# A fused attention and table-lookup kernel: another order of the first loads and of ScalarE's work in a head's slot, and three shorter forms

### What is the reference?

```python
x = x + attention(layernorm(x), Wq, bq, Wk, bk, Wv, bv, Wo, bo)   # x (4, 512, 1024), 32 heads of 32, causal
x = x + lookup_layer(layernorm(x), qweight, lut4, lut8, bias)
# lookup_layer: y_l = x @ dequant(qweight, lut4, 4).T, y_h = x @ dequant(qweight, lut8, 8).T
#               y = where(norm(x) > 64, y_h, y_l) + bias
```

### Which lines change?

Five things change. The first loads are ordered: the tiles x0 and x1 are issued first, and the next loads each behind the arrival of an earlier one; VectorE takes statistics of tile 2 only behind the low parts of tiles 0 and 1, and GpSimd makes the low part of chunk 0 behind the normalization of two tiles and that of chunk 1 behind all four. In a slot, ScalarE's `split_hi` stands between the copy into the stack and the exponential instead of at the slot's end, and so does the leaf j=2, one slot later than before. The turned scores leave out the 128 masked columns of two tiles, which makes two products of 256 and two of 128 columns, lying one behind the other. The exponential is one instruction of 768. The maxima are turned by a float32r product with the identity instead of a float32 transposition.

```diff
+PRODUCTS = ((0, 0, 0), (2, 0, 2 * P), (1, P, 4 * P), (3, P, 5 * P))
@@ sync
-            sp.dma_start(x_in[0], x[0:P, :]).then_inc(x_loaded[0], 16)
-
+            def load_x(t):
+                sp.dma_start(x_in[t], x[t * P:(t + 1) * P, :]).then_inc(x_loaded[t], 16)
+
+            load_x(0)
+            load_x(1)
+
+            sp.wait_ge(x_loaded[0], 16)
+            load_w(0)
+            sp.wait_ge(x_loaded[1], 16)
+            load_x(2)
+            sp.dma_start(bias[:, :, :], bias_cols).then_inc(small_loaded, 16)
+            sp.wait_ge(w_loaded[0], 16)
+            load_x(3)
             sp.dma_start(probs[0][0:ROWS - ROW_MASK, :], rows).then_inc(rows_loaded, 16)
-            for t in range(1, TILES):
-                sp.dma_start(x_in[t], x[t * P:(t + 1) * P, :]).then_inc(x_loaded[t], 16)
-                if t == 1:
-                    load_w(0)
+            sp.wait_ge(x_loaded[2], 16)
             load_w(1)
-            sp.dma_start(bias[:, :, :], bias_cols).then_inc(small_loaded, 16)
@@ gpsimd
             for t in range(TILES):
-                if t >= OWN:
-                    split_lo(pool, t - OWN)
+                if t == OWN:
+
+                    pool.wait_ge(xn_done, OWN)
+                    split_lo(pool, 0)
                 pool.wait_ge(stats_done, t + 1)
                 rstd(ln_mv[:, t:t + 1, 1], [ln_rs[:, i, t:t + 1] for i in range(4)])
+            pool.wait_ge(xn_done, TILES)
+            split_lo(pool, 1)
             pool.tensor_copy(identb[:, :], ident[:, :]).then_inc(consts, 1)
+            pool.tensor_copy(identr[:, :], ident[:, :]).then_inc(consts, 1)
@@ scalar, in a slot
-                first, rest = [], []
-                for o, j in leaves_of_slot(s):
-                    if leaf_engine(o, j) == BY_SCALAR:
-                        (rest if j < 4 else first).append((o, j))
+                first = [(o, j) for o, j in leaves_of_slot(s) if leaf_engine(o, j) == BY_SCALAR and j >= 4]
+                if s:
+                    first += [(o, j) for o, j in leaves_of_slot(s - 1) if j == 2]
+                rest = [(o, j) for o, j in leaves_of_slot(s) if j == 0]
                 for o, j in first:
                     leaf(o, j)
+                n = chunk_of_slot(s)
+                if n is not None and s < HEADS:
+                    split_hi(n)
...
-                    act.activation(probs[s % PROBS][:, 0:4 * P], st_ps[:, 0:512], ACT.Exp, scale=SCALE)
-                    act.activation(probs[s % PROBS][:, 4 * P:6 * P].rearrange("p (k q) -> p k q", q=P),
-                                   st_ps[:, 512:1024].rearrange("p (k q) -> p k q", q=QN)[:, :, P:QN],
-                                   ACT.Exp, scale=SCALE).then_inc(exp_done, 1)
+                    act.activation(probs[s % PROBS][:, :], st_ps[:, 0:6 * P], ACT.Exp, scale=SCALE)\
+                        .then_inc(exp_done, 1)
...
-                n = chunk_of_slot(s)
-                if n is not None:
+                if n is not None and s >= HEADS:
                     split_hi(n)
@@ vector
             x_normalize(0)
-            x_statistics(2)
             x_normalize(1)
             x_lows(0)
             x_lows(1)
+            x_statistics(2)
             x_statistics(3)
@@ tensor, scores_turned
-                for place, tile in enumerate((0, 2, 1, 3)):
-                    pe.matmul(st_ps[:, place * QN:(place + 1) * QN], ks[:, tile * P:(tile + 1) * P], qs,
-                              start=(place % 2 == 0), stop=False)
+                for tile, q0, at in PRODUCTS:
+                    pe.matmul(st_ps[:, at:at + QN - q0], ks[:, tile * P:(tile + 1) * P], qs[:, q0:QN],
+                              start=(at % 512 == 0), stop=False)
                 pe.matmul(st_ps[:, 0:P], identb[:, :], mask_kq[:, :], start=False, stop=True)
-                pe.matmul(st_ps[:, 512 + P:512 + 2 * P], identb[:, :], mask_kq[:, :], start=False, stop=True)\
+                pe.matmul(st_ps[:, 512:512 + P], identb[:, :], mask_kq[:, :], start=False, stop=True)\
                     .then_inc(st_done, 1)
@@ tensor, fill of the maxima
-                        mm = pe.transpose(tr_ps[0:ROWS, t * P:(t + 1) * P], max_cols[index % 2][:, t, :].bitcast(F32),
-                                          ident[:, :])
+                        mm = pe.matmul(tr_ps[0:ROWS, t * P:(t + 1) * P], max_cols[index % 2][:, t, :],
+                                       identr[:, :], start=True, stop=True)
```

More of the change, by code:

```diff
@@ L192, in build @@
         identb = sb("identb", [P, P], BF16)
+        identr = sb("identr", [P, P], F32R)
         mask_qk = sb("mask_qk", [P, P], BF16)
@@ L1088, in scores @@
                     pe.wait_ge(rows_set, 2)
-                    pe.wait_ge(consts, 7)
+                    pe.wait_ge(consts, 8)
                     pe.wait_ge(v_copied, 4)
@@ L1124, in attend @@
                     pe.wait_ge(pv_copied, pair)
-                for i, (tile, q0, at) in enumerate(((0, 0, 0), (2, 0, 2 * P), (1, P, 4 * P), (3, P, 5 * P))):
+                for i, (tile, q0, at) in enumerate(PRODUCTS):
                     for place in range(2):
```

### What did one profiled run look like?

One profiled execution on the slowest core, in us unless ns is written; L12 is line 12 of the kernel. 1 busy time (PEld: TensorE's weight loads), 2 busy tenths in 40 slices (PEclk: granted clock), 3 DMA queues, 4 the chain that ended last, 5 costly groups with the idle time before them and its releaser, 6 DMA issues.

```text
span 326.9 us, 4466 instructions; the slowest of 8 cores (322.0 to 326.9 us)
## 1 busy us (share of the span) xinstructions
PE 270.6 (83%) x1593; PEld 210.1 (64%) x1593; DVE 233.9 (72%) x301; ACT 167.6 (51%) x249; POOL 140.0 (43%) x166
## 2 busy tenths in 40 slices
PE   0389999994978999998998799887787697759993
PEld 0379887873957777775876578664554375537872
DVE  1867979956997578976759578978968258777441
ACT  1225584364625686557656749388532735152610
POOL 3661552523426529164466354555628212048000
PEclk9999999999799999999799999999867879996998
DMA  7841574403416346055261550545786000000003
GB/s 184 228 128 29 155 173 118 135 25 109 74 64 144 130 104 178 0 134 150 56 159 60 121 162 8 139 128 117 174 191 245 0 0 1 2 0 0 2 28 106
DMA packets 16386, 32.42 MB, mean 99 GB/s; under 512 B 7652, under 2 KB 7652, under 8 KB 16360
## 3 DMA queue, kind: packets, MB, share of 16 engines
q1 hardware_dynamic: 16360, 32.08, 36.7%
HBM read 21.59 MB, written 1.05 MB: 69 GB/s over the span
## 4 chain that ended last, share of the span: by engine, by line
PE 30%; DVE 12%; POOL 10%; ACT 7%; issue 6%; SPq 2%; DMA 2%; DVEq 0%; POOLq 0%; ACTq 0%
PE score_ps L1215 5%; PE pv_ps L1128 5%; PE k_ps L1079 4%; POOL look L519 3%; POOL max_cols L532 3%; PE q_ps L1079 3%; PE st_ps L1111 3%; SPq L419 2%; POOL w_lo L375 2%; DVE look L802 2%; PE q_ps L1215 2%; ACT look L635 2%; DVE row_max L788 2%; DVE w_lo L375 2%; PE k_ps L1215 2%
## 5 line engine op out<-in xcount | busy, mean ns | idle before, releaser
L519 POOL TENSOR_SCALAR look<-low_bit,lut_diff,lut 128x1024 f32<-128x1024 f32 x30 | 49.0, 1637 | 59.1 <-DVE look L802 33.2
L532 POOL TENSOR_SCALAR max_cols<-row_max 128x2 fp32r<-128x2 f32 x32 | 28.1, 877 | 61.1 <-DVE row_max L788 61.1
L802 DVE COPY_PREDICATED look<-masks,look 128x1024 int32<-128x1024 uint16 x32 | 45.0, 1406 | 11.1 <-POOL look L519 9.5
L609 ACT ACTIVATE w_hi<-w_raw 128x1024 fp32r<-128x1024 f32 x29 | 30.6, 1060 | 22.0 <-DMA w_raw<-w_chunks 18.9
L802 DVE COPY_PREDICATED ffn_w<-masks,look 128x1024 int32<-128x1024 uint16 x24 | 38.1, 1587 | 0.6
L635 ACT ACTIVATE look<-low_bit,lut,lut_diff 128x1024 f32<-128x1024 f32 x22 | 27.2, 1238 | 5.3 <-DVE ffn_w L802 5.1
L815 DVE TENSOR_TENSOR masks<-words,places 128x1024 uint16<-128x1024 uint16 x32 | 29.2, 928 | 0.1
L787 DVE TENSOR_REDUCE row_max<-score_ps 128x1 f32<-128x256 f32 x32 | 13.4, 420 | 21.8 <-PE score_ps L1100 21.6
L1079 PE MATMUL k_ps<-xT_hi,w_hi 128*128 128x512 f32 (+1 forms) x72 | 28.8, 400 | 0.0
L709 ACT ACTIVATE probs<-st_ps 128x512 f32<-128x512 f32 x32 | 19.1, 598 | 18.6 <-PE st_ps L1114 17.8
L1079 PE MATMUL q_ps<-xT_hi,w_hi 128*128 128x256 f32 x64 | 22.4, 350 | 7.6 <-ACT values L671 4.5
(11 more groups left out here) (196 smaller groups left out, 684.6 us busy)
## 6 DMA issues: line engine op xcount, KB each, us to landing
w_raw<-w_chunks SPq DMA_DIRECT2D x29, 512.0 KB, 4.8
stack<-qk_parts SPq DMA_DIRECT2D x96, 96.0 KB, 2.1
ffn_w<-x SPq DMA_DIRECT2D x4, 512.0 KB, 8.1
late<-w_chunks SPq DMA_DIRECT2D x3, 512.0 KB, 16.0
late<-x SPq DMA_DIRECT2D x2, 512.0 KB, 6.9
out<-values SPq DMA_DIRECT2D x4, 256.0 KB, 3.0
words<-qweight SPq DMA_DIRECT2D x8, 64.0 KB, 3.8
late<-bo SPq DMA_DIRECT2D x1, 512.0 KB, 10.2
```

The costliest lines, as they stand in the source:

```text
L519: pool.tensor_scalar(look_buffer(o, LEAF_TO[j]).bitcast(F32), low_bit[:, :], lut_diff[:, o, j:j + 1], lut[:, o, 2 * j:2 * j + 1], ALU.mult ...
L532: pool.tensor_scalar(hi, row_max[par][:, :], -1.0, None, ALU.mult).then_inc(neg_max_hi, 1)
L609: act.activation(w_hi[n % RING][:, :], raw_chunk(n), ACT.Copy).then_inc(w_hi_done, 1)
L802: dve.copy_predicated(dst, masks[plane][:, :], src).then_inc(dq_done, 1)
```

### How fast was the old version?

| | |
|---|---|
| median of 3 runs | 329.18 us |
| the profiled execution's own time | 328.78 us |
| span of the core shown | 326.9 us (8 cores: 322.0 to 326.9) |
| busy TensorE, VectorE, ScalarE, GpSimd | 270.6, 233.9, 167.6, 140.0 us |
| 0 to 20 us: TensorE, VectorE busy | 5.21, 10.92 us |
| 112 to 152 us: TensorE, VectorE, ScalarE, GpSimd busy | 38.30, 31.85, 26.51, 19.95 us of 40 |
| 152 to 192 us, the same | 34.96, 27.52, 26.09, 20.24 us of 40 |
| ScalarE's high part of a chunk (L609), one | 1060 ns, x29 |
| ScalarE's leaf (L635), one | 1238 ns, x22 |
| ScalarE's exponential of 512 and of 256 (L709, L710) | 598 and 379 ns, one each per head |
| ScalarE idle before the copy (L682), before the exponential (L709) | 22.1 and 18.6 us over 32 heads |

### What was predicted before the run?

TensorE was taken as the limit in the slots, and its wait for the tiles in the first 19 us. 329.2 - 4 (start) - 4 (ScalarE's order) - 1 (shorter forms) + 1 (given back) = 321 us, 8 in 10 between 315 and 327.

### Faster or slower?

Faster: a run takes 1.6% less time than it did.

The changed kernel takes 322.94 us (median of 4 runs, 322.87 to 324.59) against 328.75 us before (4 runs, 327.51 to 329.98): a ratio of 0.9838, with a 95% interval from 0.9802 to 0.9874, or 5.8 us less. Where the time went can be read off by stage.

The account below looks back on a forecast made before the run.

Parts of the forecast that it names:

- the early start: At the kernel's start: first projection some 5 us earlier, at 13 to 14 us; about 1 us goes back, so -4 us.
- the shorter forms: In the slots: four turned products from 0.48 to 0.36 us, two transpositions from 0.22 to about half; together -1 us.
- the high part and a leaf: In the slots: both behind ScalarE's copy remove most of TensorE's 6.4 and 0.8 us waits for it; -4 us.
- the price of 128 columns: In the slots: if time goes with columns, four turned products fall to 0.36 us; narrow products may not shrink in full.
- What is given back: Beside the slots' main path: VectorE and GpSimd, with their chain of maxima and selections, take back about 1 us.
- The other side: In the slots: 128-column products cost several passes, high part delays attention up to 0.5 us; about 333 us (slower: 0.07).

### Why was the prediction right in direction and size, and wrong in its terms?

The forecast was 321 us, in a range from 315 to 327, as a sum of four terms on 329.2 us; measured were 322.94 us. The total came out partly by luck: the term for the early start was much too large, and the shorter forms and a higher granted clock partly made up for it.

- **The main cause: the second leaf in front of the copy.** ScalarE takes its instructions in order, and in five of 32 slots two leaves (steps of 1.24 us that build the looked-up weights) stood ahead of a copy of the turned row maxima, which has to free the bank into which TensorE turns next. With the second leaf alone moved behind the copy the kernel took 324.05 us against 328.55 us (ratio 0.9870, 0.9816 to 0.9925), and TensorE's waits in the slots fell from 18.64 to 16.30 us; with only the high part of a weight chunk moved (13 slots, 1.06 us each) it took 329.8 against 328.94 us (1.0030, 0.9998 to 1.0062), with waits of 19.45 us. The forecast named "the high part and a leaf" together and took 4 us for them; with both moved and nothing else, 325.46 against 328.94 us were measured (ratio 0.9871, about 4.2 us). The size was about right, but half of the mechanism, the high part, gave nothing: on the mean span of the eight cores, averaged over runs, moving it alone cost 1.4 us (323.60 to 325.04 us), and moving both gave 3.0 us where the leaf alone gave 5.0. The Trainium skill, "TensorE: Matmul & The Clock Gate", section "Architectural detail: the array is 16× 32×32, not 1× 128×128", says that ScalarE's queue is strictly first in, first out. The trace agrees: a copy whose maxima were turned by 185.0 us started at 187.76 us, right behind two leaves and a high part.
- **The early start: forecast at -4 us, the term that was mis-sized.** The step was that only about 1 us of the start would be given back. The first projection did start earlier, by 2.5 us (18.34 to 15.82 us, mean of eight cores) and not by 5, mainly because tile 1's statistics began at 7.2 us where I expected the tile at 5.5 us. Then nearly all went back: the second projection moved by 0.2 us, since tile 2's statistics now came 3.9 us later and the low part of chunk 1 waits for all four normalized tiles. By the first copy of the slots the whole start is worth 0.2 us in the trace. In time it is worth little or nothing: the changed kernel with the old start took 324.30 us (0.9875 of the kernel before, against 0.9838 with the new one, with intervals that overlap), and its mean span over the cores was 318.90 us, against 319.39 us with the new start. The new start alone measured 0.9870, from runs that spread from 324.48 to 329.94 us with a median of 327.18 us. In its trace the 1.9 us lie in the slots, where nothing was changed and TensorE waited as long as before (18.54 and 18.64 us), but the mean granted clock was 0.965 against 0.952: this gain went with the clock, not with the earlier start.
- **The shorter forms (turned scores without the masked columns, one exponential instead of two, maxima turned by a float32r product): forecast at -1 us, measured alone at 0.9969 (0.9915 to 1.0022).** The step that missed is the price of 128 columns. The four turned products fell by 0.066 us a head (0.563 to 0.497) where I took 0.12, and the maxima by a float32r product did not halve but took 0.048 us more (0.181 to 0.229). Over 32 heads this is 2.1 us less and 1.5 us more, 0.6 us in all. The whole effect is larger than these two distances: with the three forms alone the slots took 161.15 instead of 163.43 us, at the same granted clock (0.953 and 0.952) and with nearly the same waits (18.43 and 18.64 us), and the mean span over the cores was 322.20 against 323.60 us over the runs. So the sum of -1 us was not far off, though neither of the two prices in it was right.
- **What is given back: forecast at +1 us, from VectorE's and GpSimd's chain.** TensorE's waits for the copy fell by 5.8 us (9.76 to 3.99 us in the slots), but all its waits by only 2.1 us (18.64 to 16.55 us): waits for the bank of the transpositions behind VectorE's low part of the attention grew from 1.16 to 3.60 us and those behind ScalarE's copy of a turned weight from 1.80 to 2.81 us. More was given back than I took, and by the holders of the transpositions' bank rather than by GpSimd's maxima (2.38 to 2.65 us).
- **What the waits do not explain.** The slots shrank by 4.85 us. The waits are 2.1 us of this, and the forms about 2.1 us, as measured with the forms alone outside the waits; 0.7 us remain. The mean granted clock over the slots was 0.952 of its upper level (2.4 GHz; the lower is 1.2 GHz) before and 0.962 after (means of eight cores); 0.010 of the some 145 us in which TensorE did not wait is about 1.5 us, an estimate from these rows, so that the clock is large enough for the rest. That the shorter waits raised the clock is not shown: with the new first loads alone the slots had 0.965 with waits as before, and behind them 0.899 against 0.928. With the leaf alone moved, though, the clock over the whole span was higher in each of five runs (0.965 to 0.971) than in any of nine before (0.944 to 0.955), and about half of that kernel's gain in the slots (2.6 of 4.9 us) lies outside the waits. What raised it stays open.
- **The other side** was put at 333 us: narrow products that cost more, and attention held up by the high part ahead of the exponential. Neither showed as such: the four products took less time, not more, and TensorE's wait for the exponential in the slots is 1.0 us before and 1.1 us after. Only the turned maxima cost more with a float32r product.

### What carries over to other kernels?

Look for the few iterations in which an in-order engine has the most work in front of something that the bottleneck waits for, and move the longest piece that nobody needs soon behind it: here five moved instructions of 1.24 us gave what 13 moved ones of 1.06 us did not. A mean over all iterations hides this; list the delay slot by slot. Try the pieces of such a move one at a time: the high part, moved alone, cost 1.4 us on the mean span of the cores. An earlier first step is worth only what the second step can follow: when loads are reordered, follow the last tile too, not only the first.

### What did the runs show that I had not expected?

- Four float32r products with half of two of them cut away (1,024 columns to 768) took 0.497 instead of 0.563 us from their start to the next instruction: 12% less for 25% fewer columns.
- Two float32 transpositions of 100 rows against two float32r products with the identity of the same size: 0.181 and 0.229 us to the next instruction, while the chain of the slowest core showed one pair with 0.22 and 0.18 us. A single place in a chain gave the wrong sign.
- Moving the high part alone, out of 13 of the 32 slots' ends to behind the copy, took 1.7 us off the wait for the copy (9.76 to 8.04 us, mean of eight cores) and put 1.6 us onto the wait for GpSimd's maxima (2.38 to 4.01 us).
